# Attention in a convolution block: all eight p times v tiles of a head in one visit

## The diff under test

In heads 0 to 9 the visit at step 5 is dropped, and the visit at step 1 of the next head does all eight tiles of the head. Heads 10 and 11 keep visits of four. As up to ten tiles must now be kept, the ring has ten places for the first 80 tiles: six in p_f and four in x (xy, row blocks 2 to 5), which aren't read between the normalisation and head 10. After tile 79 is used, those four blocks are loaded again from memory, and VectorE waits for them before it adds the first parts of the output. For the last 16 tiles the ring is p_f alone. Chain steps move between the steps of a head: the v chain is spread 2, 2, 2 instead of 3, 2, 1, and the chain of the next q and k starts one step later except in head 0. At step 5 the transposes of v and one chain step now stand between the first two max tiles.

```diff
@@ -43,6 +43,7 @@
     BLOCKS = S // BLOCK
     LAG = 2
     PF = 6
+    RING = 10
     VISIT = 4
     LAST = PAIRS - 1
     X_LOW_POOL, X_LOW_DVE = (0, 1), (2, 3, 4, 5)
@@ -54,9 +55,10 @@
     MAXES = {2: (0,), 3: (1, 2), 4: (3,), 5: (4, 5), 6: (6, 7)}
     MAXES_OUT = {2: (0,), 3: (1,), 4: (2,), 5: (3, 4, 5), 6: (6, 7)}
 
-    V_STEPS = {1: range(0, 3), 2: range(3, 5), 3: range(5, 6)}
-    V_STEPS_0 = {0: range(0, 2), 1: range(2, 4), 2: range(4, 5), 3: range(5, 6)}
-    QK0_STEPS = {3: range(0, 1), 4: range(1, 3), 5: range(3, 4), 6: range(4, 6)}
+    V_STEPS = {1: range(0, 2), 2: range(2, 4), 3: range(4, 6)}
+    V_STEPS_0 = {0: range(0, 2), 1: range(2, 4), 2: range(4, 6)}
+    QK0_STEPS = {4: range(0, 2), 5: range(2, 3), 6: range(3, 6)}
+    QK0_STEPS_0 = {3: range(0, 2), 4: range(2, 3), 5: range(3, 4), 6: range(4, 6)}
     QK1_STEPS = {7: range(0, 3), 8: range(3, 6)}
 
     inv_dram = nc.dram_tensor("inv_scratch", [2, S], F32, kind="Internal").ap()
@@ -117,6 +119,15 @@
 
     def part_ends(c, k):
         return k == part_pairs(c) - 1
+
+    place = {}
+    last_in, held_by = {}, {}
+    for s in range(TILES):
+        at = s % RING if s < turn else (s - turn) % PF
+        held_by[s] = last_in.get(at)
+        last_in[at] = s
+        place[s] = at
+    RELOADED = range(CT - (RING - PF), CT)
 
     finals = [(j, i) for i in range(NH) for j in range(CT)]
 
@@ -178,6 +189,7 @@
         ps_c = [ps(f"ps_c{i}", [P, HALF]) for i in range(2)]
 
 
+        x_back = {j: sem(f"x_back{j}") for j in RELOADED}
         x_in = {j: sem(f"x_in{j}") for j in range(CT) if j != GT - 1}
         x_half_in = [sem(f"x_half_in{i}") for i in range(NH)]
         gmean_in = sem("gmean_in")
@@ -300,6 +312,10 @@
                           ps_o[:, half_of(c[1])]][(c[0] + 4 * c[1]) % 5] for c in finals if c[0] < CT - 1}
         final_bank |= {(CT - 1, i): ps_c[i][:] for i in range(NH)}
 
+        def p_of(s):
+
+            return p_f[:, place[s], :] if place[s] < PF else xy[:, CT - RING + place[s], :]
+
         def y_of(j, i):
             return xy[:, j, half_of(i)]
 
@@ -383,6 +399,12 @@
                     spread_rcp(hd - 1)
                 if t == 7 and hd + 1 < HEADS:
                     turn_max(hd + 1)
+                if s == turn + 2:
+
+                    sp.wait_ge(pv, turn)
+                    sp.wait_ge(p_sum, added(turn - 1))
+                    for j in RELOADED:
+                        sp.dma_start(xy[:, j, :], x_dram[j // GT, :, j % GT, :]).then_inc(x_back[j], 16)
                 if s in unit_at and unit_at[s] + 1 < len(units):
                     load_raw(unit_at[s] + 1)
             spread_rcp(HEADS - 1)
@@ -422,7 +444,7 @@
                     wait(pool, sums_turned, hd)
                 else:
                     pool.wait_ge(p_sum, added(s) - 1)
-                nc.gpsimd.tensor_tensor(sums[:], p_f[:, (s - 1) % PF, :] if t == 1 else sums[:], p_f[:, s % PF, :],
+                nc.gpsimd.tensor_tensor(sums[:], p_of(s - 1) if t == 1 else sums[:], p_of(s),
                                         ALU.add).then_inc(p_sum, 1)
 
             def o_low(n):
@@ -571,10 +593,11 @@
                 if s < TILES:
                     act.wait_ge(scores, s + 1)
 
-                    wait(act, pv, s - PF + 1)
-                    if s >= PF:
-                        act.wait_ge(p_sum, added(s - PF if (s - PF) % KT else s - PF + 1))
-                    nc.scalar.activation(p_f[:, s % PF, :], ps_s[:], ACT.Exp, scale=SCALE).then_inc(p_exp, 1)
+                    before = held_by[s]
+                    if before is not None:
+                        act.wait_ge(pv, before + 1)
+                        act.wait_ge(p_sum, added(before if before % KT else before + 1))
+                    nc.scalar.activation(p_of(s), ps_s[:], ACT.Exp, scale=SCALE).then_inc(p_exp, 1)
                 if t == 1 and 1 <= hd < HEADS - 1:
                     read_qk(("qk", hd + 1, 1))
                 if t in (3, 4) and hd + 1 < HEADS:
@@ -693,6 +716,8 @@
             def add_part(c):
 
                 j, i = divmod(c, NH)
+                if j in RELOADED:
+                    dve.wait_ge(x_back[j], 16)
                 dve.wait_ge(chain_done, first_out + c + 1)
                 nc.vector.scalar_tensor_tensor(y_of(j, i), ps_c[c % 2][:], bout[:, j:j + 1], y_of(j, i),
                                                ALU.add, ALU.add).then_inc(y_part, 1)
@@ -879,7 +904,7 @@
                     if h == 0:
                         pe.wait_ge(v_done, NH * (n + 1))
                 for i in range(NH):
-                    last = nc.tensor.matmul(ps_o[i * D:(i + 1) * D, half_of(h)], v[:, n % 2, t, h, :], p_f[:, u % PF, half_of(i)],
+                    last = nc.tensor.matmul(ps_o[i * D:(i + 1) * D, half_of(h)], v[:, n % 2, t, h, :], p_of(u)[:, half_of(i)],
                                             start=(t == 0), stop=(t == KT - 1))
                 last.then_inc(pv, 1)
 
@@ -984,7 +1009,7 @@
                 hd, t = divmod(s, KT)
                 maxes = (MAXES if hd + 2 < HEADS else MAXES_OUT).get(t, ()) if hd + 1 < HEADS else ()
                 v_steps = (V_STEPS if hd else V_STEPS_0).get(t, range(0)) if n + 1 < PAIRS else range(0)
-                qk0_steps = QK0_STEPS.get(t, range(0)) if n + 1 < PAIRS else range(0)
+                qk0_steps = (QK0_STEPS if hd else QK0_STEPS_0).get(t, range(0)) if n + 1 < PAIRS else range(0)
                 out_items = list(out_steps.get(s, ()))
 
                 def run_v(js):
@@ -1024,8 +1049,8 @@
                     if hd == HEADS:
                         run_items(len(out_items))
                         turn_part(hd)
-                    if s > LAG + 1:
-                        for u in range(s - LAG - VISIT + 1, s - LAG + 1):
+                    if hd:
+                        for u in range(s - KT - 1 if s < turn + KT else s - LAG - VISIT + 1, s - LAG + 1):
                             values(u)
                     if 0 < hd < HEADS:
                         turn_part(hd)
@@ -1056,21 +1081,23 @@
                 if t == 5:
                     for m in maxes[0:1]:
                         next_max(hd + 1, m)
-                    for u in range(s - LAG - VISIT + 1, s - LAG + 1):
-                        values(u)
                     if n + 1 < PAIRS:
                         turn_v(("v", n + 1, hd % 2))
+                        run_qk0(qk0_steps)
+                    else:
+                        for u in range(s - LAG - VISIT + 1, s - LAG + 1):
+                            values(u)
                     for m in maxes[1:2]:
                         next_max(hd + 1, m)
-                    run_qk0(qk0_steps)
                     run_items(len(out_items))
                     for m in maxes[2:]:
                         next_max(hd + 1, m)
                 if t == 6:
+                    run_qk0(qk0_steps[0:1])
                     run_items(1)
                     for m in maxes[0:1]:
                         next_max(hd + 1, m)
-                    run_qk0(qk0_steps)
+                    run_qk0(qk0_steps[1:])
                     run_items(2 if maxes else len(out_items))
                     for m in maxes[1:]:
                         next_max(hd + 1, m)
```

## The program it belongs to

```python
xs = gn(x).reshape(b, c, s).transpose(0, 2, 1)            # s = 1024, c = 768
q, k, v = split(xs @ in_proj_w.T + in_proj_b, 3)          # 12 heads of 64
scores = einsum('bhqd,bhkd->bhqk', q, k) / sqrt(64)
attn = softmax(scores, axis=-1)
out = einsum('bhqk,bhkd->bhqd', attn, v)                  # "p times v"
return x + (out @ out_proj_w.T + out_proj_b)
```

## Baseline

| what | before |
|---|---|
| time, median of 3 runs | 457.07 us (456.34 to 459.61) |
| the profiled execution: its time | 459.53 us |
| the profiled execution: span of its slowest core | 457.7 us (cores 453.5 to 457.7) |
| mean granted TensorE clock of the cores | 0.990 to 1.000 |
| TensorE (PE) busy | 446.7 us, 98% of the span |
| VectorE (DVE), ScalarE (ACT), GpSimd (POOL) busy | 255.3, 216.0, 259.0 us |
| chain of work that ended last: share of PE | 94% |
| waits of PE between 60 and 420 us, all that the trace names | 0.7 us, one wait |
| a max tile with no visit behind it, start to next start (218.87 to 219.33 us) | 0.46 us |
| one chain step of three products, start to next start (228.14 to 228.83 us) | 0.69 us |

### One profiled run, no edit

One profiled execution on the slowest core, in us unless ns is written; L12 is line 12 of the kernel. 1 busy time (PEld: TensorE's weight loads), 2 busy tenths in 40 slices (PEclk: granted clock), 3 DMA queues, 4 the chain that ended last, 5 costly groups with the idle time before them and its releaser, 6 DMA issues.

```text
span 457.7 us, 5270 instructions; the slowest of 8 cores (453.5 to 457.7 us)
## 1 busy us (share of the span) xinstructions
PE 446.7 (98%) x1982; PEld 310.8 (68%) x1982; DVE 255.3 (56%) x396; ACT 216.0 (47%) x265; POOL 259.0 (57%) x123
## 2 busy tenths in 40 slices
PE   7999999999999999999999999999999999999995
PEld 6877768666766766676676668667766765866684
DVE  3579455556566555645665665556365667621345
ACT  1765655546436535444564364365455672433010
POOL 2523195574755665745847556657548686659400
PEclk9799999999999999999999999999999999999999
DMA  7421101100100210201012001101010101011017
GB/s 212 140 69 37 35 1 36 58 5 31 58 1 0 58 36 1 59 1 56 3 35 59 0 2 58 34 3 57 1 29 31 36 23 37 0 58 36 1 42 257
DMA packets 9770, 19.40 MB, mean 42 GB/s; under 512 B 2096, under 2 KB 3088, under 8 KB 9744
## 3 DMA queue, kind: packets, MB, share of 16 engines
q1 hardware_dynamic: 8736, 17.48, 12.6%
q10 hardware_dynamic: 1008, 1.57, 0.9%
HBM read 15.81 MB, written 3.19 MB: 42 GB/s over the span
## 4 chain that ended last, share of the span: by engine, by line
PE 94%; DMA 2%; DVE 1%; ACT 1%; issue 0%; SPq 0%; POOL 0%; DVEq 0%; ACTq 0%
PE ps_c L821 21%; PE ps_o L882 19%; PE ps_c L825 10%; PE ps_s L1015 10%; PE ps_s L1009 10%; PE ps_m L849 9%; PE ps_c L896 3%; PE ps_c L897 3%; PE ps_c L898 3%; DMA xy<-x_dram 2%; PE ps_c L870 1%; PE ps_o L821 1%; PE ps_s L919 1%; PE ps_m L864 1%; PE ps_o L825 1%
## 5 line engine op out<-in xcount | busy, mean ns | idle before, releaser
L425 POOL TENSOR_TENSOR sums<-sums,p_f 128x1024 f32<-128x1024 f32 x72 | 172.0, 2389 | 94.5 <-ACT p_f L577 93.9
L677 DVE TENSOR_REDUCE nmx_half<-ps_m 128x1 f32<-128x512 f32 x184 | 118.4, 685 | 105.7 <-PE ps_m L849 105.3
L577 ACT ACTIVATE p_f<-ps_s 128x1024 f32<-128x1024 f32 x96 | 98.4, 1025 | 143.1 <-PE ps_s L1015 142.8
L882 PE MATMUL ps_o<-p_f,v 128*64 128x512 f32 x384 | 87.7, 598 | 0.0
L1009 PE MATMUL ps_s<-qa,ka 128*128 128x512 f32 x192 | 60.0, 394 | 0.8 <-ACT p_f L577 0.8
L1015 PE MATMUL ps_s<-qb,kb 65*128 65x512 f32 x192 | 60.7, 397 | 0.0
L821 PE MATMUL ps_c<-xh,wqk_h 128*128 128x512 f32 x144 | 58.7, 407 | 0.6 <-ACT xh L479 0.6
L882 PEld LDWEIGHTS ps_o<-p_f,v 128*64 128x64 f32 x384 | 25.4, 136 | 49.6 <-issue 46.4
L849 PE MATMUL ps_m<-ka,qa 128*128 128x512 f32 x184 | 58.4, 398 | 0.0
L821 PE MATMUL ps_c<-xh,wqk_l 128*128 128x512 f32 x144 | 56.9, 395 | 0.0
L425 POOL TENSOR_TENSOR sums<-p_f 128x1024 f32<-128x1024 f32 x12 | 29.6, 2462 | 46.3 <-ACT p_f L577 46.3
(11 more groups left out here) (169 smaller groups left out, 534.4 us busy)
## 6 DMA issues: line engine op xcount, KB each, us to landing
w_raw<-w_qk_dram SPq DMA_DIRECT2D x11, 384.0 KB, 3.2
rcp<-inv_scratch SPq DMA_DIRECT2D x24, 128.0 KB, 3.0
xy<-x_dram SPq DMA_DIRECT2D x5, 512.0 KB, 9.1
w_raw<-w_out_dram SPq DMA_DIRECT2D x6, 384.0 KB, 3.1
w_raw<-w_v_dram SPq DMA_DIRECT2D x4, 384.0 KB, 3.7
out_dram<-xy SPq DMA_DIRECT2D x6, 256.0 KB, 2.4
out_dram<-xy ACTq DMA_DIRECT2D x5, 256.0 KB, 2.5
xy<-x_dram SPq DMA_DIRECT2D x2, 256.0 KB, 8.2
```

The costliest lines, as they stand in the source:

```text
L425: nc.gpsimd.tensor_tensor(sums[:], p_f[:, (s - 1) % PF, :] if t == 1 else sums[:], p_f[:, s % PF, :], ALU.add).then_inc(p_sum, 1)
L577: nc.scalar.activation(p_f[:, s % PF, :], ps_s[:], ACT.Exp, scale=SCALE).then_inc(p_exp, 1)
L677: nc.vector.tensor_reduce(nmx_half[:, m, i:i + 1], bank[:, half_of(i)], AX_X, ALU.max, negate=True).then_inc(max_done, 1)
L882: last = nc.tensor.matmul(ps_o[i * D:(i + 1) * D, half_of(h)], v[:, n % 2, t, h, :], p_f[:, u % PF, half_of(i)], start=(t == 0), stop=(t = ...
```

## Forecast, written ahead of the run

The prediction took TensorE, busy 98% of the span, to set the time. Its terms, 457.1 - 2.0 + 3.5, summed to about 458.5 us; it forecast 458.2 us, range 455.0 to 460.5.

## Measured

Change in run time: +0.56%.

| what | before | after |
|---|---|---|
| median of 9 runs each, us | 457.11 (456.27 to 459.61) | 460.64 (459.28 to 461.52) |
| ratio to the kernel before, 95% interval | 1 | 1.0056 (1.0037 to 1.0075) |
| profiled execution: its time, us | 459.53 | 460.70 |
| profiled execution: span of the slowest core, us | 457.7 (cores 453.5 to 457.7) | 458.8 (cores 455.8 to 458.8) |
| mean granted clock of the cores | 0.990 to 1.000 | 0.992 to 1.000 |

By the ratio the change makes the kernel slower by 0.6% (0.4 to 0.8%), which is about 2.6 us; the two medians lie 3.5 us apart.

A forecast was written before the change was run, and what follows sets the result against it.

The forecast's parts named there:

- The first step: Whole kernel: TensorE, busy 98% of the span and hardly waiting mid-kernel, sets the time, so only changes to its own sequence count.
- the ring in x and the reload have slack: The longer ring and the reload of x in head 10 were said to have slack; no time was added for them.
- The second step: Ten dropped visits of p times v: entry and exit cost 0.25 us each, 2.5 us together, of which 2.0 us are saved.
- The 0.5 us taken off again: Transposes of v, now entered from a max tile instead of a visit, give some back: 2.5 us becomes 2.0 us saved.
- The third step: Max tiles 4 and 5 lose the visit's cover: TensorE waits 0.3 us, perhaps 0.45 us with weight reload; nine heads, about 3.5 us.
- VectorE's side: VectorE normalises the head before first, so reduces max tile 4, started at 223.03 us, only from 224.01 to 225.30 us.
- TensorE's arrival: TensorE reaches the second half of max tile 5 about 1.98 us after max tile 4 starts, at 225.01 us.
- one head stood for nine: The wait read at 223.03 us, 0.3 to perhaps 0.45 us, was applied to all nine normalising heads: about 3.5 us.
- No change within 1%: Whole kernel: time stays within 1% of before, chance 0.87, against 0.06 faster and 0.07 slower by over 1%.
- The strongest case for the other side: VectorE gets to max tile 4 early enough, so only the saving is left, 454.8 us.

## Afterwards

### Why the prediction was right in its direction and short in both of its terms

The main cause of the measured slowdown is a new wait of TensorE for VectorE at step 5. Max tiles 4 and 5 of the next head share one tensor in PSUM. The dropped visit of p times v, 3.6 us long, used to stand between them and hid the time in which VectorE divides the head before (1.40 us) and only then reduces max tile 4. The wait costs 5.4 us in heads 1 to 9, and the saving by the merged visits gives back 2.3 us of them. With the division alone moved to step 7, the changed kernel took 0.9927 of the time of the kernel before instead of 1.0056, and its nine heads 5.39 us less. Putting the old kernel's visit behind max tile 5, with one chain step ahead of it as in the changed kernel, made that kernel slower by 1.6%, with the same 18 waits of the weight loads for VectorE (7.8 us in all, as in the changed kernel), so the order alone makes the wait.

The first step, that TensorE's own sequence sets the time, held outside this wait: in heads 1 to 9 the changed kernel loses 3.06 us, close to the loss of the whole kernel (1.0056 of 457.1 us is 2.6 us more, by the interval 1.7 to 3.4 us). That the ring in x and the reload have slack held too, as far as it shows: with them in place and the wait taken away, the kernel is faster than before, 0.9927 (0.9900 to 0.9955).

The second step was the saving by ten entries and exits fewer, 0.25 us each or 2.5 us, of which 2.0 us were counted. The mechanism held. With the division moved, nine heads are 2.33 us shorter than before, although a wait of 0.2 us a head is left on the weight loads. So 2.0 us for ten visits was too low, as nine heads alone show more. From max tile 4 of step 5 to the next scores a head takes 2.12 us for 5.80 us (223.03 to 228.83 us in the kernel before), 3.68 us less, and the visit at step 1 takes 7.02 us for 3.59 us, 3.43 us more. The difference is the 0.25 us that was worked out first. The 0.5 us taken off again, because the transposes of v would be dearer behind a max tile, didn't show: they take 0.36 us there and took 0.41 us behind a visit.

The third step was the loss of cover, and this is the one that failed in its size: 3.5 us were predicted for nine heads, 5.4 us were measured. The mechanism was the predicted one in place, order and engine. VectorE's side was read rightly for the head that was looked at: the second reduction of max tile 4 ends 2.27 us after max tile 4 starts, before (223.03 to 225.30 us) and after (223.51 to 225.78 us). What went wrong first is TensorE's arrival. TensorE was said to reach the second half of max tile 5 at 1.98 us after the start of max tile 4, with about 0.2 us for entry and exit on top of the steps between. With the division moved, the first half comes at 1.59 us (220.33 to 221.92 us) and the second 0.23 us later, at 1.82 us. So VectorE is 0.45 us late and not 0.3 us, and the scores come 0.54 us later (2.66 us for 2.12 us), where at most 0.45 us were allowed for. The second fault is that one head stood for nine: in heads 2, 4, 6 and 8 VectorE is 0.13 us later still, and the scores come 0.67 us later. Five heads at 0.54 us and four at 0.67 us are the 5.4 us. The first half of max tile 5 waits too, but that costs nothing beyond this, as the second half has the later release: the halves start 0.60 us apart, and the two reductions end as far apart.

The Trainium skill, "TensorE: Matmul & The Clock Gate", section "Step-by-step: what each phase is for", says that the engine can pull a weight load ahead of matmuls still running, so that the next weights load while the current matmul runs. The trace agrees where nothing holds the load up: the loads of max tile 4 begin 0.23 us before its matmuls (223.28 and 223.51 us). Behind the wait the load and the matmul of the second half both start at 225.84 us, and the scores follow that half after 0.33 us, where matmuls of a max tile otherwise follow each other every 0.23 us. So of the loss in a head about 0.1 us goes to a load that couldn't run ahead, and the greater part to VectorE being late.

Both terms were too small, and their errors partly cancel: -2.0 + 3.5 = +1.5 us was the sum, nine heads show -2.33 + 5.39 = +3.06 us, and the whole kernel +2.6 us. The sum of the terms is 458.6 us; the forecast of 458.2 us lies below it without a reason. The median after, 460.64 us, lies 0.1 us above the upper end of the range (460.5); by the ratio to 457.1 us it is 459.7 us, inside it. "No change within 1%" was right, with some luck, since the two errors have opposite signs in the sum. The strongest case for the other side, that VectorE gets to max tile 4 early enough, didn't come about by itself. With the division moved it did, at 3.3 us less than the kernel before by the ratio (2.1 to 4.6 us), where the prediction had 2.3 us (454.8 us; its own saving of 2.0 us would give 455.1 us).

### What to carry to other kernels

A block of work that you take away may have been the cover for a hand-over between two engines. Before you merge or move work on the bounding engine, list which buffer is written before the block and again after it, and ask how long its reader takes in the worst case (over all rounds of the loop, as one head wasn't like the next here), with everything that stands ahead of the read in the reader's queue. If the cover is gone, the cheapest mend may be on the other engine: here, work of VectorE that nobody was waiting for could go behind work that TensorE was waiting for.

### What the runs showed of the hardware that wasn't expected

The wait is almost invisible in the usual places. TensorE's busy share stayed at 98%, since the pair of matmuls with the wait in it counts as 1.09 us of work, and among TensorE's own waits between 60 and 420 us there is a single row of 0.5 us. It shows on the weight loads (7.8 us, 18 times), in the chain (VectorE 9% instead of 1%) and in the period of a head.

A short wait of TensorE cost slightly more than the time by which the other engine was late. VectorE's reduction ended 0.45 us after the point at which the second half of max tile 5 starts when the division is moved away, and the scores came 0.54 us later than there. The load starts 0.06 us after the reduction ends (225.78 and 225.84 us), and the matmul starts with its load instead of 0.23 us behind it.
